# Five short warm-up matmuls added and one paced warm-up matmul halved in a one-layer transformer kernel

### What is the reference?

```python
def reference(x, Wq, Wk, Wv, Wo, w_gate, w_up, w_down):
    x = x + attn(layernorm(x), Wq, Wk, Wv, Wo)      # 16 heads, Dh = 8, causal softmax over 512 tokens
    return x + ffn(layernorm(x), w_gate, w_up, w_down)

def ffn(x, w_gate, w_up, w_down):                   # 128 -> 352 -> 128
    h = silu(fp4_linear(x, w_gate)) * fp4_linear(x, w_up)
    return fp4_linear(h, w_down)                    # fp4_linear: both operands FP4-quantised in blocks of 16
```

### What does the change do?

Behind the eight wide warm-up matmuls come five of 128 columns, which wait for nothing. The second paced matmul has 256 columns in place of 512.

```diff
-WARM = (S, P, S, S)
+WARM = (S, P, S, S // 2)
...
     "pe":
-        "D.0.8:0 D.2.1:0 D.3.1:0 XNT.0:0 PQ.0:0 C.0.1:12 XNT.1:3 ...
+        "D.0.8:0 D.1.5:0 D.2.1:0 D.3.1:0 XNT.0:0 PQ.0:0 C.0.1:12 XNT.1:3 ...
```

### Where does the old version spend its time?

The page is one execution under the profiler, slowest core; times in us unless marked ns, Lnnn a source line. Parts: engine busy times, 40 slices in busy tenths (PEclk is TensorE's granted clock), DMA queues, the critical chain, the costliest instruction groups (busy, mean ns, idle before and its releaser), DMA issues.

```text
span 74.7 us, 2301 instructions; the slowest of 8 cores (72.5 to 74.7 us)
## 1 busy us (share of the span) xinstructions
PE 69.2 (93%) x890; PEld 48.8 (65%) x890; DVE 58.9 (79%) x152; ACT 50.1 (67%) x127; POOL 43.2 (58%) x97
## 2 busy tenths in 40 slices
PE   3998998999999999999999999999999989889860
PEld 1314587669869675665757767667886679578550
DVE  4778824979999899997999999969827889786600
ACT  3941743487998819829899998999896445626330
POOL 6657508894057398196149898604869884592000
PEclk9999999999999999999999999999999999999999
DMA  0997100007465000000000000000000000101011
GB/s 0 245 141 239 42 0 0 4 9 203 117 172 142 15 0 0 1 2 9 1 1 9 1 1 0 9 1 1 0 9 0 0 0 0 44 0 35 0 35 35
DMA packets 3674, 2.84 MB, mean 38 GB/s; under 512 B 464, under 2 KB 3536, under 8 KB 3664
## 3 DMA queue, kind: packets, MB, share of 16 engines
q1 hardware_dynamic: 3392, 2.57, 13.5%
q10 hardware_dynamic: 272, 0.13, 0.6%
HBM read 1.25 MB, written 0.26 MB: 20 GB/s over the span
## 4 chain that ended last, share of the span: by engine, by line
PE 78%; DVE 6%; ACT 5%; issue 4%; POOL 4%; POOLq 0%; DVEq 0%
PE bank L1067 14%; PE bank L978 7%; PE bank L1036 6%; PE bank L1122 6%; PE bank L1004 6%; PE bank L993 5%; PE bank L1049 5%; PE bank L915 2%; PE bank L950 2%; PE bank L1077 2%; PE bank L1094 2%; PE bank L1105 2%; PE bank L941 2%; PE bank L1022 2%; ACT qs L670 2%
## 5 line engine op out<-in xcount | busy, mean ns | idle before, releaser
L712 ACT ACTIVATE pt<-bank 128x512 f32<-128x512 f32 (+1 forms) x44 | 21.8, 558 | 4.7 <-PE bank L1049 2.4
L837 DVE TENSOR_REDUCE maxs<-bank 128x1 f32<-128x384 f32 (+1 forms) x32 | 17.9, 611 | 0.6 <-PE bank L1004 0.4
L627 POOL TENSOR_SCALAR_AFFINE_SELECT pt<-pt 128x512 f32<-128x512 f32 x16 | 10.0, 635 | 5.1 <-ACT pt L712 5.0
L1067 PE MATMUL bank<-pt,vaug 128*32 128x128 f32 x320 | 11.2, 276 | 0.0
L915 PE MATMUL bank<-warm 128*128 128x128 bf16 (+1 forms) x61 | 8.9, 286 | 1.3 <-DVE warm L770 1.2
L837 DVE TENSOR_REDUCE tokq<-bank 128x2 f32<-128x512 f32 (+1 forms) x12 | 7.7, 682 | 2.7 <-PE bank L993 2.5
L1067 PEld LDWEIGHTS bank<-pt,vaug 128*32 128x32 f32 x320 | 8.0, 109 | 1.4 <-DVE maxs L837 0.2
L978 PE MATMUL bank<-maskb,identb 128*128 128x128 bf16 (+2 forms) x44 | 8.0, 269 | 0.0
L915 PEld LDWEIGHTS bank<-warm 128*128 128x128 bf16 x61 | 4.9, 106 | 4.4 <-issue 1.6
L993 PE MATMUL bank<-kd,qs 32*128 32x128 f32 (+1 forms) x64 | 5.5, 345 | 0.2 <-ACT qs L670 0.2
L1036 PE MATMUL bank<-qe,ks 32*128 32x128 f32 x96 | 5.5, 281 | 0.0
(11 more groups left out here) (163 smaller groups left out, 158.5 us busy)
## 6 DMA issues: line engine op xcount, KB each, us to landing
kstack<-kparts SPq DMA_DIRECT2D x6, 128.0 KB, 2.4
wraw<-w_ffn SPq DMA_DIRECT2D x3, 192.0 KB, 5.5
qstack<-qparts SPq DMA_DIRECT2D x6, 64.0 KB, 2.0
wa<-w_attn SPq DMA_DIRECT2D x1, 256.0 KB, 4.2
out<-x_binade SPq DMA_DIRECT2D x4, 64.0 KB, 1.6
xs<-x ACTq DMA_DIRECT2D x1, 128.0 KB, 3.3
xs<-x SPq DMA_DIRECT2D x1, 128.0 KB, 3.1
wstack<-w_stack SPq DMA_DIRECT2D x1, 128.0 KB, 4.1
```

The source lines that it names most:

```text
L627: nc.gpsimd.affine_select(out=w, in_=w, compare_op=ALU.is_ge, fill=0.0, base=0, pattern=[[0, A], [1, P]], channel_multiplier=-1).then_inc( ...
L712: nc.scalar.activation(pt_of(i)[:, ss[0]:ss[-1] + 1, a, 0:w], scores_of("E", i, u)[:, 0:len(ss) * w].rearrange("p (s n) -> p s n", s=len(ss)),
L837: nc.vector.tensor_reduce(maxima(i, a, ss) if i < FIRST else maxs[:, i - FIRST, ss[0], a:a + 1], v, AX, ALU.max, negate=True).then_inc(s_r ...
L1067: last = nc.tensor.matmul(pv_bank(i)[VW * a:VW * (a + 1), tile(s // PAIR)], vaug[:, j, A * s + a, :], pt_of(i)[:, s, a, tile(j)], start=(n ...
```

### How fast was the old version?

| What | Before |
|---|---|
| median time | 76.54 us |
| lowest, highest of 3 runs | 76.52, 80.44 us |
| profiled execution: its own time, and span of its slowest core | 76.54 us, 74.7 us |
| spans of cores 0 to 7 | 72.8, 74.7, 72.8, 72.9, 73.0, 72.9, 74.7, 72.5 us |
| busy share, core 6: TensorE, VectorE, ScalarE, GpSimd | 93%, 79%, 67%, 58% |
| start of the first transpose, cores 0 to 7 | 5.56, 6.42, 5.64, 5.58, 5.74, 5.47, 5.93, 5.42 us |

### What was predicted before the run?

TensorE, busy for 93% of the span, was taken as the bound; early clocks on all cores would give a slowest span of 73.1 to 73.5 us, plus 1.84 us outside it. Predicted 75.2 us, range 74.8 to 76.6 us.

### What happened to the run time?

The edit cost 3.4% of the run time.

| What | Before | After |
|---|---|---|
| median time, 4 executions each | 76.53 us (76.24 to 80.44) | 79.16 us (78.75 to 80.33) |
| ratio, with its 95% interval | | 1.034 [1.027, 1.040] |
| profiled execution: time, span of the slowest core | 76.54 us, 74.7 us | 78.75 us, 77.0 us |

The kernel became slower.

The account below looks back on a forecast made before the run.

Parts of the forecast that it names:

- the warm-up, in part: Warm-up ahead of the paced matmuls: a longer unbroken run lifts the clock early; late core 6 lost 2.1 us before.
- the size: Slowest core's span 73.1 to 73.5 us if every clock rises early, plus 1.84 us: 74.9 to 75.3 us.
- the added work: Five short warm-up matmuls add 0.53 us; early cores' first transpose moves from 5.56 to about 5.85 us, with 1.9 us to spare.
- The step that failed: From first score matmul to span: core 6's 2.1 us later score start was said to reappear in spans, 74.7 against 72.8 us.
- The strongest way to the other side: One core of eight still reaches its first projections at the lower clock, plus 0.3 us of warm-up: about 76.8 us.
- A second step that failed on some cores: Start of a core whose input lands late, as core 1's: its clock rises early too, span 73.5 us; held likelier than not.
- the prediction's own other side: At the first projections, one core of eight still at the lower clock, with 0.3 us of added warm-up: about 76.8 us.

### Why was the prediction wrong?

The prediction was 75.2 us, and 79.16 us were measured.

**The main cause.** In each execution beside the result, one to three of the eight cores end late, and by the profile such a core waits, some 18 us behind the warm-up, for the last transfers into `qstack` and `kstack`, two operands of later score matmuls; its granted clock then falls to 0.50 for some 6.8 us. Executions in which this happens take 78.6 us or more and are called struck here. In the profiled execution one core waited 1.36 us and ended at 77.0 us, while a core that had run step for step with it up to there, and found its loads in time, ended at 72.9 us. With the last two of the twelve transfers left out, all else as after the change, the kernel took 75.11 us, and in its profile no core waited and no core's clock fell in the middle. That all four executions beside the result were struck is partly chance: in all it was 16 of 28.

**What was right: the warm-up, in part.** The prediction held that more unbroken warm-up work lets the clock rise early on every core. On all eight cores of the profiled execution the pair of mask matmuls behind the warm-up took 0.59 us, where two cores had needed 1.06 us, and the scores began by 8.80 us, where these had begun at 10.43 and 10.57 us. But the input of those two cores had also come sooner, so the count carries more weight: on one chip 32 of 144 cores had the span of a late riser (73.9 to 76 us) without the longer warm-up, and 3 of 64 with it. The Trainium skill, "TensorE: Matmul & The Clock Gate", section "What's actually happening", has two levels of the clock, 1.2 and 2.4 GHz. The trace agrees, with 0.43 and 0.21 us between 512-column matmuls.

**What was right: the size.** It put executions in which all cores rise early at 74.9 to 75.3 us. They were there: 6 of 18 executions on one chip took 74.80 to 75.11 us. And with the two transfers left out, the warm-up of before took 76.80 us against 75.11 us with the longer one, a gain of 1.7 us, though on two chips.

**What was half right, and did not matter.** By the prediction the added work moves the first transpose of cores with early data to about 5.85 us, a loss of up to 0.3 us. In the profiled execution that held on two cores, which had the tile ready at 5.36 and 5.39 us and began at 5.80 us. On the other six the transpose followed the tile by 0.14 us, as it did before: the short matmuls either ran at the upper level already (0.05 to 0.06 us apart instead of 0.11 us) or were done in time.

**The step that failed.** The prediction passed from the time at which the scores of the first tile begin straight to the span, since the one followed the other on all eight cores of the profile before (scores at 8.15 to 10.57 us, spans of 72.5 to 74.7 us). That leaves out the loads of the stacks, which do not follow TensorE. On the cores before that were early, the first matmul that needs them stood at 23.64 to 24.14 us, and the last of the loads was issued at 20.7 to 21.6 us and needs 2.0 us to land, which left a margin of 0.2 to 1.0 us. The narrowest stood on core 2 of the kernel before (the last issue of the loads, then the first matmul that needs them; 23.88 - 21.64 - 2.0):

```profile
21.64 0.60 SPq L533 DMA_DIRECT2D qstack<-qparts  x1
...
23.88 0.34 PE L1004 MATMUL bank<-kstack,qstack 64*128 64x384 bf16 x2
```

So the wait was a term put at nothing; it measured 1.36 us, and the fall of the clock behind it another 2.7 us. The profile before showed neither that this wait had happened nor that it could cost more than its own length. The strongest way to the other side was sought in a core that still rises late (76.8 us), and the larger one was in the loads.

**A second step that failed on some cores.** The prediction held it likelier than not that a core whose input lands late would rise early too, with a span of 73.5 us. In the profiled executions with a longer warm-up, three of the four cores with the tile ready at 5.93 us or later rose late all the same (their pair of mask matmuls took 1.06 us), and two of them ended at 75.2 and 74.9 us in runs of the changed kernel. Of its 12 executions that were not struck five took 76.45 to 76.96 us, which is the prediction's own other side.

**The hidden stake of before.** Before had the same weak place. One of its four executions beside the first result took 80.44 us, and on another chip it took 79.77 us, with 6 of 7 executions at 79.59 us or above. A kernel with the halved paced matmul alone, without one more instruction, was struck there too (81.59 us), its profile showing waits of 2.43 to 2.69 us on three cores. Late cores were not seen to wait: on the two of the profile before, TensorE came to the loads at 25.9 us, 1.9 us later than on the others in the mean, while the last of the loads was issued at 22.6 us, 1.4 us later than on the others.

**Why it happens more often with the change.** The count shows that it does: 16 of 28 executions of the changed kernel were struck against 9 of 43 of the kernel before, where the latter was mostly spared. Why is not settled. Two causes were thought of. More cores are early, so more are exposed; but on two chips with records of every core, those that rose late (by spans of 73.9 to 76 us) went only from 34 of 224 to 17 of 192, while the struck ones (spans above 76 us) went from 7 of 224 to 18 of 192, so exposure alone is too little. Or the ten additional instructions let TensorE fetch its next instructions earlier, into the last loads: where the ten were replaced by two at nearly the same warm-up, 3 of 6 executions were still struck, against 3 of 11 of before, which speaks against it without ruling it out. The traces keep it open: in four profiles of the changed kernel the fetch began 1.2 to 1.5 us before TensorE came to the stacks on 8 of 32 cores, two of them among the three that waited. In the five profiles of the other kernels with all twelve transfers it was never more than 0.93 us before (40 cores), not even with ten more instructions for matmuls of 16 columns; with the last two transfers left out it was so on 1 of 16 cores. A third, that cores in step slow each other's instruction fetches, was not tried.

**What delays the loads.** The records show a 16 KB instruction fetch that begins while the last transfers are moving, no packet of the loads for a microsecond, and then the last nine packets, the share of one DMA engine. The twin core's fetch began 0.04 us after the last packet of its loads and delayed none. It is the same on every core of the nine profiled executions with all twelve transfers. On the 12 cores that waited, 12 to 167 packets of the loads came after the start of the fetch, and the last nine began within 0.02 us of its end; on the 60 that did not wait it was at most 10 packets, and no such gap. So the nine packets stand behind the fetch, as far as times can show it; no run moved the fetch alone. It takes a late issue too: on the 12 cores the last load was issued at 21.5 to 22.5 us, and the first use would have stood 1.5 to 2.7 us behind that. Why SyncE issued late is open. The Trainium skill, "Runtime: NRT & Kernel Launch", section "Instruction fetch mechanics", says that instructions are refilled in blocks of 16 KiB over DMA and that this cost is mostly hidden. The trace agrees on the size (7 fetches, 0.11 MB); on the 12 cores that waited the cost was not hidden.

### What carries over to other kernels?

A gain early in a kernel moves TensorE towards every transfer that is not moved with it: before it is counted, list the later waits for loads and their margin on the early cores, not on the slow core that the page shows. A wait of one or two microseconds on TensorE can cost three times its length when the clock falls behind it, here 4.1 us for 1.4 us. And where the slowest of eight cores is the metric and an accident strikes one core in ten, most executions are struck; count executions rather than trust a median of a few. When two profiles differ in a core's early part, compare when its input was ready first.

### What did the hardware show that was not expected?

- The clock fell after the wait, not in it: on the core that waited until 25.52 us the granted clock was 1.00 from 24 to 26 us, 0.73 from 26 to 28 us and 0.50 from 28 to 32 us, with TensorE busy throughout the later stretches.
- A longer wait need not lower the clock: 2.12 us on one core left it at 1.00, 1.36 us on another cost 2.7 us more. Of the 12 cores that were seen to wait, for 1.36 to 2.69 us, ten lost the clock, and those with 1.57 and 2.12 us kept it. What decides was not tried.
- The granted clock of the page does not show a late rise. It reads 1.00 on the cores where the pair of mask matmuls took 1.06 us, twice the pace of the upper level; only the pace of like instructions shows it. A fall in the middle does show.
- SyncE's issue of two stack transfers took 1.24 us in one place and, one pair earlier or later, 1.57, 1.93 and 2.58 us on cores 5, 6 and 2 of the same execution.
- Chips differ: the kernel before took 76.50 to 76.68 us in the median on two chips and 79.77 us on a third.
- Instruction fetches and data packets meet: on all 12 cores that waited the nine late packets began within 0.02 us of the end of a 16 KB fetch, which had lasted 0.9 to 2.2 us.
